# A two-layer graph-attention kernel: the last of eight units put in a new order

## The chip, the cores and the metric

One Trainium2 chip, the same program on 8 cores, each with its own 16 of the 128 examples; no core waits for another. A core has TensorE (PE, matrix products into PSUM), VectorE (DVE), ScalarE (ACT), GpSimd (POOL) and DMA queues, here started by SyncE (SP). Each engine works off its own queue of instructions in the order in which the program wrote them; semaphores order the engines among each other. The metric is the device time of the slowest core in microseconds. The profile shows core 7, the slowest (225.7 us; the others 225.1 to 225.6).

## The reference, cut to what matters

```python
# x (128,128,384), adj (128,128,128); L = 2 layers, H = 384
h = x
for l in range(2):
    m_left, m_right = h @ W_left[l].T, h @ W_right[l].T
    u_left, u_right = (h @ m_left^T) / sqrt(H), (h @ m_right^T) / sqrt(H)       # per example
    u = u_left * adj_tri + u_left * diag_mask + u_right * swapaxes(adj_tri)
    e = exp(u) * adj
    attention = e / (sum(e, axis=2) + 1e-10)
    h_lin = h @ W_lin[l].T + b_lin[l]
    ctx = attention @ h_lin
    h = relu((ctx - mean) / (std(ddof=1) + 1e-3) * ln_a[l] + ln_b[l])
out = layernorm(x + h, eps=1e-5)
```

## The kernel before

A core's 16 examples ("batches") are taken in quads of four. A **unit** is one layer of one quad, so there are eight: (layer, quad) = (0,0), (0,1), (0,2), (1,0), (0,3), (1,1), (1,2), (1,3). Unit 7 is `LAST`; unit 6 before it is called `v` in the code, unit 7 `u`. Both are layer 1, whose result goes to the output.

All products are made in three passes of rounded 32-bit numbers: every operand X is split into X_hi (ACT rounds it) and X_lo (DVE or POOL: X - X_hi), and PE adds hi*hi, hi*lo and lo*hi (`three_passes`, L431). So behind each product come two steps before its result can be an operand.

The steps of a unit:
- **Side products** `sides(u, k)` (L450): W_left or W_right times h, three chunks of 128, so nine matmuls, into a bank of `ps_r`. In unit 7 they are done for two batches at a time (256 columns): k = 0 to 5 for batches 0 and 1, 6 to 11 for 2 and 3. ACT copies (`sides_high`, g_hi), DVE subtracts (`sides_low`, g_lo, L794).
- **Linear map** `linear(u, b)` (L483): nine matmuls of 384 columns for one batch; DVE adds the bias (`linear_sum`, L805), ACT makes lin_hi (L635), POOL lin_lo (L1150). In unit 7 batch 3 the bias is two more matmuls with `bias_hi`, `bias_lo` and DVE makes lin_lo (`linear_low_last`, L811, as for batch 2).
- **Scores** `scores(u, b)` (L497) into `ps_u`, needing g_hi and g_lo. Then softmax's parts: DVE `select_scores` (L820), `mask_scores` (L828), ACT `exponentials` (L644), DVE `attention` (L835), ACT `attention_high` (p_hi, L653), DVE `attention_low` (p_lo, L843). In unit 7 they run for batches 0 and 1 together, then batch 2 and batch 3 each alone.
- **Context** `context(u, b)` (L513): three matmuls into bank b % 2 of `ps_c`. In unit 6 ACT copies it to `y` (`take_context`, L665), and the bank is free again. In unit 7 nothing is copied: what follows reads PSUM.
- **Layer norm**: DVE statistics (`layer_stats` L855, `layer_moments` L861, L866), POOL's square root (`deviation`, L1161), DVE `layer_den`, `layer_scale`, `layer_bias` (L875, L882, L889). Then one of two paths. *POOL's path*: ACT `normalise` (L693), POOL `scale_a` (L1172) and `shift_b` (L1177). *DVE's path*: `scale_a` (L911) and `affine` (L919). `by_gpsimd` (L87) says which batch takes which.
- **Residual and output norm**: `add_residual` on DVE (relu and add in one, L933) or, for unit 7's batches 0 and 1, `relu_out` on ACT (L684) and `add_residual` on POOL (L1184). Then DVE `output_stats` (L941), `output_moments`, `output_variance`, POOL's power (`output_rstd`, L1167), DVE `output_bias` (L961), and the final scaling: ACT `output_norm` (L671) for unit 6, and for unit 7 `end_norm` on ACT (L677) or DVE (L967). SP stores unit 6 as one 768 KB transfer and unit 7's batches one by one (L425).

Units 0 to 6 come from loops; for unit 7 each engine's order is written out by hand. The banks of `ps_r` are handed out round robin over four: `RING_ORDER_LAST` lists the users of unit 7 in order, and a user waits until the one four places before it has been read out by DVE (`wait_bank`, L436). The order of unit 7's part, as PE has it, with unit 6's contexts between:

```python
            for k in range(NG):                      # NG = 6; unit 6's contexts 0, 1 | 2 | 3 after k = 0, 1, 2
                sides(LAST, k)
                for b in context_after(LAST - 1, k):
                    context(LAST - 1, b)
```

then linear map 0, scores 0 and 1, linear map 1, side products 6 to 11 with context(7,0), context(7,1) and linear map 2 behind the second, third and fourth of them, scores 2 and 3 (their last chunk together at the end), linear map 3, context(7,2), context(7,3).

Of the kernel before, what the change touches and what calls it, by code (L numbers as in the profile page):

```python
# [26 lines left out]
QB = 4  # L27


def gnn_attention_resnorm_kernel(nc, x_nat, x0_t, x_t, adj_pair, w0_blocks, w1_side, w_lin_t, rows, cols, out):  # L30
# [106 lines left out]
    with ctx:  # L137
# [292 lines left out]
        def _(pe):  # L430
# [52 lines left out]
            def linear(u, b):  # L483
# [73 lines left out]
            for b in context_after(LAST - 1, -1):  # L557
                context(LAST - 1, b)
            for k in range(NG):
                sides(LAST, k)  # L560
                for b in context_after(LAST - 1, k):
                    context(LAST - 1, b)
            linear(LAST, 0)
            scores(LAST, 0)
            scores(LAST, 1)
            linear(LAST, 1)
            for k in range(NG, 2 * NG):
                sides(LAST, k)
                if k == NG + 1:
                    context(LAST, 0)  # L570
                if k == NG + 2:
                    context(LAST, 1)
                if k == NG + 3:
                    linear(LAST, 2)
            for b in (2, 3):
                scores(LAST, b, range(HC - 1))
            for b in (2, 3):
                scores(LAST, b, range(HC - 1, HC))
            linear(LAST, 3)
            context(LAST, 2)  # L580
            context(LAST, 3)

        @block.scalar
        def _(act):
# [158 lines left out]
            linear_high(LAST, 0)
            exponentials(LAST, 0)
            attention_high(LAST, 0)
            for k in range(NG, 2 * NG):
                sides_high(LAST, k)
                if k == NG:
                    linear_high(LAST, 1)
                if k == NG + 1:  # L750
                    bias_high()
                if k == NG + 3:
                    normalise(LAST, 0)
# [543 lines left out]
```

## Time and profile before

| | us |
|---|---|
| median of 3 runs (lowest, highest) | 227.99 (227.7, 228.71) |
| the profiled execution: its own time | 227.42 |
| its span, core 7 | 225.7 |
| PE busy | 209.5 (93%) |
| DVE busy | 163.3 (72%) |
| ACT busy | 112.6 (50%) |
| POOL busy | 110.8 (49%) |

The span runs from the first to the last instruction of the core; 1.7 us of the execution's time lie outside it. PE's matmuls overlap by pipelining, so what one costs is the distance between two starts and not the duration shown. The bracket at the end of a row is the idle time of that engine ahead of it and what ended it. "x2" is two instructions in one row with their joint time. PEclk is TensorE's granted clock as a share of its higher level, 2.4 GHz.

### The profile page before, as it was taken

What the parts mean: (1) busy time and instruction counts of PE and PEld (TensorE: products, weight loads), DVE (VectorE), ACT (ScalarE), POOL (GpSimd) and SP (SyncE); (2) the same over time, 40 slices, a digit from 0 to 9 for tenths busy, and PEclk for the clock granted to TensorE, in tenths of its full rate; (3) what the DMA queues carried; (4) which work ended last, traced back from release to release, by engine and by line L of the source; (5) the groups of instructions that cost most, each with busy time, mean ns of one, the idle gap of its engine ahead of it and who ended that gap; (6) DMA issues with size and microseconds to landing.
All of it is one profiled execution on the core that took longest, in us unless ns stands there. A gap on an engine that the chain in (4) does not pass through costs nothing.

```text
span 225.7 us, 3337 instructions; the slowest of 8 cores (225.1 to 225.7 us)
## 1 busy us (share of the span) xinstructions
PE 209.5 (93%) x1176; PEld 186.3 (83%) x1176; DVE 163.3 (72%) x365; ACT 112.6 (50%) x209; POOL 110.8 (49%) x115
## 2 busy tenths in 40 slices
PE   7899999999999999999999999999999988999700
PEld 2588998899889988899889978899889978989600
DVE  2566877379644885388779946488789967999794
ACT  4448625431539225623586138933586158442752
POOL 2006956461524513451369553461369434787682
PEclk9999999999999999999999999999999999999975
DMA  6998840200233002410331005600310181200042
GB/s 149 283 299 262 231 150 0 96 1 0 72 81 130 0 26 64 130 63 9 81 85 64 0 0 151 131 0 12 79 52 1 31 250 56 85 3 0 0 174 105
DMA packets 11248, 19.22 MB, mean 85 GB/s; under 512 B 1760, under 2 KB 8800, under 8 KB 11232
## 3 DMA queue, kind: packets, MB, share of 16 engines
q1 hardware_dynamic: 10944, 18.62, 28.3%
q10 hardware_dynamic: 288, 0.39, 0.7%
q8 instruction: 9, 0.15, 0.3%
q14 instruction: 7, 0.06, 0.1%
HBM read 12.72 MB, written 3.15 MB: 70 GB/s over the span
## 4 chain that ended last, share of the span: by engine, by line
PE 72%; DVE 14%; ACT 4%; issue 3%; DMA 3%; POOL 2%; POOLq 0%; SPq 0%; DVEq 0%; ACTq 0%
PE ps_r L434 16%; PE ps_r L433 16%; PE ps_r L432 16%; PE ps_u L432 4%; PE ps_u L434 4%; PE ps_u L433 4%; DMA h<-x_t 3%; PE ps_c L432 2%; PE ps_c L434 2%; PE ps_c L433 2%; DVE y L919 2%; PE ps_r L474 2%; PE ps_r L468 2%; PE ps_r L471 2%; DVE y L933 2%
## 5 line engine op out<-in xcount | busy, mean ns | idle before, releaser
L794 DVE TENSOR_TENSOR g_lo<-ps_r,g_hi 128x512 fp32r<-128x512 f32 (+1 forms) x54 | 33.5, 627 | 33.6 <-ACT g_hi L625 33.4
L1150 POOL TENSOR_TENSOR lin_lo<-lin,lin_hi 128x384 fp32r<-128x384 f32 x30 | 30.5, 1031 | 47.6 <-ACT lin_hi L635 47.6
L434 PE MATMUL ps_r<-h_hi,ws_lo 128*128 128x512 f32 (+1 forms) x144 | 52.6, 365 | 0.0
L433 PE MATMUL ps_r<-h_lo,ws_hi 128*128 128x512 f32 (+1 forms) x144 | 52.6, 365 | 0.0
L432 PE MATMUL ps_r<-h_hi,ws_hi 128*128 128x512 f32 (+1 forms) x144 | 52.4, 364 | 0.0
L625 ACT ACTIVATE g_hi<-ps_r 128x512 fp32r<-128x512 f32 (+1 forms) x54 | 29.3, 548 | 27.4 <-PE ps_r L434 21.7
L1145 POOL TENSOR_TENSOR h_lo<-h,h_hi 128x512 fp32r<-128x512 f32 x21 | 29.3, 1407 | 20.5 <-ACT h_hi L594 20.5
L635 ACT ACTIVATE lin_hi<-lin 128x384 fp32r<-128x384 f32 x31 | 15.5, 523 | 34.6 <-DVE lin L805 34.6
L434 PE MATMUL ps_r<-wl_hi,h_lo 128*128 128x384 f32 x96 | 32.3, 336 | 0.0
L433 PE MATMUL ps_r<-wl_lo,h_hi 128*128 128x384 f32 x96 | 32.3, 336 | 0.0
L432 PE MATMUL ps_r<-wl_hi,h_hi 128*128 128x384 f32 x96 | 32.3, 336 | 0.0
L434 PEld LDWEIGHTS ps_r<-h_hi,ws_lo 128*128 128x128 f32 x144 | 27.0, 188 | 4.5
L432 PEld LDWEIGHTS ps_r<-h_hi,ws_hi 128*128 128x128 f32 x144 | 27.1, 188 | 3.7
L433 PEld LDWEIGHTS ps_r<-h_lo,ws_hi 128*128 128x128 f32 x144 | 27.1, 188 | 3.6
L432 PE MATMUL ps_u<-g_hi,h_hi 128*128 128x256 f32 x96 | 26.9, 281 | 1.0 <-DVE g_lo L794 1.0
L433 PE MATMUL ps_u<-g_lo,h_hi 128*128 128x256 f32 x96 | 26.6, 278 | 0.0
L434 PE MATMUL ps_u<-g_hi,h_lo 128*128 128x256 f32 x96 | 26.6, 277 | 0.0
L432 PEld LDWEIGHTS ps_u<-g_hi,h_hi 128*128 128x128 f32 x96 | 18.1, 188 | 1.4 <-DVE g_lo L794 1.2
L432 PEld LDWEIGHTS ps_r<-wl_hi,h_hi 128*128 128x128 f32 x96 | 18.0, 188 | 0.1
L433 PEld LDWEIGHTS ps_r<-wl_lo,h_hi 128*128 128x128 f32 x96 | 18.0, 188 | 0.1
L433 PEld LDWEIGHTS ps_u<-g_lo,h_hi 128*128 128x128 f32 x96 | 18.0, 188 | 0.0
L434 PEld LDWEIGHTS ps_u<-g_hi,h_lo 128*128 128x128 f32 x96 | 18.0, 188 | 0.0
(98 smaller groups left out, 383.0 us busy)
## 6 DMA issues: line engine op xcount, KB each, us to landing
h<-z_t SPq DMA_DIRECT2D x64, 48.0 KB, 1.9
h<-x_t SPq DMA_DIRECT2D x3, 768.0 KB, 8.2
x_res<-x_nat SPq DMA_DIRECT2D x3, 768.0 KB, 5.9
out<-y SPq DMA_DIRECT2D x3, 768.0 KB, 4.1
y<-w_lin_t SPq DMA_DIRECT2D x2, 576.0 KB, 7.7
masks<-adj_pair SPq DMA_DIRECT2D x4, 256.0 KB, 3.3
adj_nat<-adj_pair SPq DMA_DIRECT2D x4, 256.0 KB, 3.8
h<-x_t SPq DMA_DIRECT2D x3, 256.0 KB, 6.0
```

The costliest lines, as they stand in the source:

```text
L432: pe.matmul(out_ap, a_hi, b_hi, start=first, stop=False)
L433: pe.matmul(out_ap, a_hi, b_lo, start=False, stop=False)
L434: return pe.matmul(out_ap, a_lo, b_hi, start=False, stop=last)
L468: pe.matmul(o, a_hi, b_hi, start=c == 0, stop=False)
L471: pe.matmul(o, a_lo, b_hi, start=False, stop=False)
L474: last = pe.matmul(o, a_hi, b_lo, start=False, stop=c == HC - 1)
L625: nc.scalar.activation(g_hi[:, m, bs.start:bs.stop, side * S:(side + 1) * S], group_bank(u, k, bs), ACT.Copy).then_inc(g_hi_done, 1)
L635: nc.scalar.activation(lin_hi[u % 2][:, b, 0:H], lin_sum(u, b), ACT.Copy).then_inc(lin_hi_done, 1)
L794: nc.vector.tensor_tensor(g_lo[at], group_bank(u, k, bs), g_hi[at].bitcast(fp32), ALU.subtract).then_inc(g_lo_done, 1)
L919: nc.vector.scalar_tensor_tensor(y[n][:, b, 0:H], y[n][:, b, 0:H], k_ln[n][:, b:b + 1], b_row, ALU.mult, ALU.add).then_inc(affine_done, 1)
L1145: nc.gpsimd.tensor_tensor(split_chunk(h_lo, u, c), h32_chunk(u, c), split_chunk(h_hi, u, c).bitcast(fp32), ALU.subtract).then_inc(h_lo_don ...
L1150: nc.gpsimd.tensor_tensor(lin_lo[u % 2][:, b, 0:H], lin32[:, b, :], lin_hi[u % 2][:, b, 0:H].bitcast(fp32), ALU.subtract).then_inc(lin_lo_ ...
```

## The change

Only unit 7's part of each queue is rewritten, apart from two steps that leave it.

- PE: side product 1 goes ahead of unit 6's contexts 0 and 1, and contexts 2 and 3 each come one side product later. Context(7,0), context(7,1) and linear map 2 stand behind side products 8, 9 and 11. Scores 2 and 3 are whole. Context(7,2) stands between the second and third chunk of linear map 3. The ring's order follows.
- Batch 2 of unit 7 leaves POOL's path for DVE's (`by_gpsimd`). Both of its DVE steps and those of batch 3 now write back to the context's PSUM bank; `y` is first written by the residual.
- The end order of batches is 0, 1, 2, 3 (was 0, 1, 3, 2): ACT scales 0, 1, 2 and DVE 3 (was 2).
- `bias_high` and `bias_low` are done in unit 1.
- ACT, DVE and POOL have new orders throughout unit 7. Among them: ACT copies unit 6's context 0 ahead of its first g_hi copy; it does g_hi 7 to 11 in a row and normalises batches 0 and 1 after them; unit 5's output norms 1 to 3 stand later; the softmax of batch 2 is no longer side by side with batch 3's; on DVE `output_stats(7,0)` stands ahead of `mask_scores` of batch 3.

```diff
-        return layer(u) == 1 and b in {LAST: (0, 1, 2), LAST - 1: (1, 2, 3)}.get(u, (0, 1))
+        return layer(u) == 1 and b in {LAST: (0, 1), LAST - 1: (1, 2, 3)}.get(u, (0, 1))
...
-    RING_ORDER_LAST = ([("g", k) for k in range(NG)] + [("l", 0), ("l", 1)] + [("g", k) for k in range(NG, NG + 4)]
-                       + [("l", 2)] + [("g", k) for k in range(NG + 4, 2 * NG)] + [("l", 3)])
+    RING_ORDER_LAST = ([("g", k) for k in range(0, 6)]
+                       + [("l", 0), ("l", 1)]
+                       + [("g", k) for k in range(6, 12)]
+                       + [("l", 2), ("l", 3)])
...
-        END_ORDER = [0, 1, 3, 2]
-        ACT_ENDS, DVE_ENDS = [0, 1, 3], [2]
+        END_ORDER = [0, 1, 2, 3]
+        ACT_ENDS, DVE_ENDS = [0, 1, 2], [3]
...
-        POOL_RES, DVE_RES = [0, 1], [3, 2]
+        POOL_RES, DVE_RES = [0, 1], [2, 3]
...
             def bias_high():
-
+                act.wait_ge(tab_loaded, 16)
                 nc.scalar.activation(bias_hi[:, :], b_lin[1], ACT.Copy).then_inc(bias_hi_done, 1)
...
                 attention_high(u, 0)
+                if u == 1:
+                    bias_high()
...
-                    nc.vector.scalar_tensor_tensor(y[n][:, b, 0:H], context_of(u, b, slice(0, H)), mv[n][:, b, 0:1], a_row,
-                                                   ALU.subtract, ALU.mult).then_inc(scale_a_done, 1)
+                    nc.vector.scalar_tensor_tensor(context_of(u, b, slice(0, H)), context_of(u, b, slice(0, H)),
+                                                   mv[n][:, b, 0:1], a_row, ALU.subtract, ALU.mult).then_inc(scale_a_done, 1)
...
-                    nc.vector.scalar_tensor_tensor(y[n][:, b, 0:H], y[n][:, b, 0:H], k_ln[n][:, b:b + 1], b_row,
-                                                   ALU.mult, ALU.add).then_inc(affine_done, 1)
+                    nc.vector.scalar_tensor_tensor(context_of(u, b, slice(0, H)), context_of(u, b, slice(0, H)),
+                                                   k_ln[n][:, b:b + 1], b_row, ALU.mult, ALU.add).then_inc(affine_done, 1)
...
-                    nc.vector.scalar_tensor_tensor(y[n][:, b, 0:H], y[n][:, b, 0:H], 0.0, residual(u)[:, b, :],
+                    nc.vector.scalar_tensor_tensor(y[n][:, b, 0:H], context_of(u, b, slice(0, H)), 0.0, residual(u)[:, b, :],
                                                    ALU.max, ALU.add).then_inc(res_done, 1)
...
+            linear(u, 3, range(HC - 1))
+            context(u, 2)
+            linear(u, 3, range(HC - 1, HC))
+            context(u, 3)
```

Three places show the new orders. First ACT at the start of unit 7, from unit 5's output norm 0 on (L671, after L681): y<-ps_c is a copy of a context of unit 6, g_hi one of a side product. Before:

```order
L671 ACTIVATE y<-y,nb_o,rstd_o 128x384
L635 ACTIVATE lin_hi<-lin 128x384 x2
L625 ACTIVATE g_hi<-ps_r 128x2x128
L671 ACTIVATE y<-y,nb_o,rstd_o 128x384
L665 ACTIVATE y<-ps_c 128x385 x2
L625 ACTIVATE g_hi<-ps_r 128x2x128
L671 ACTIVATE y<-y,nb_o,rstd_o 128x384
L665 ACTIVATE y<-ps_c 128x385
```

After:

```order
L681 ACTIVATE y<-y,nb_o,rstd_o 128x384
L645 ACTIVATE lin_hi<-lin 128x384 x2
L675 ACTIVATE y<-ps_c 128x385
L635 ACTIVATE g_hi<-ps_r 128x2x128
L675 ACTIVATE y<-ps_c 128x385
L635 ACTIVATE g_hi<-ps_r 128x2x128 x2
L675 ACTIVATE y<-ps_c 128x385
```

The copies of contexts 0 and 1 have moved ahead of unit 5's output norms, and the first ahead of g_hi 0.

Second, PE at the end of the program, around linear map 3's third and last chunk; the rows into ps_c are contexts (7,2) and (7,3), those with row_mean the bias. Before:

```order
L432 MATMUL ps_r<-wl_hi,h_hi 128x384
L433 MATMUL ps_r<-wl_lo,h_hi 128x384
L434 MATMUL ps_r<-wl_hi,h_lo 128x384
L493 MATMUL ps_r<-bias_hi,row_mean 128x384
L494 MATMUL ps_r<-bias_lo,row_mean 128x384
L531 MATMUL ps_c<-lin_hi,p_hi 128x386
L536 MATMUL ps_c<-lin_lo,p_hi 128x386
L538 MATMUL ps_c<-lin_hi,p_lo 128x386
```

After:

```order
L536 MATMUL ps_c<-lin_hi,p_hi 128x386
L541 MATMUL ps_c<-lin_lo,p_hi 128x386
L543 MATMUL ps_c<-lin_hi,p_lo 128x386
L434 MATMUL ps_r<-wl_hi,h_hi 128x384
L435 MATMUL ps_r<-wl_lo,h_hi 128x384
L436 MATMUL ps_r<-wl_hi,h_lo 128x384
L498 MATMUL ps_r<-bias_hi,row_mean 128x384
L499 MATMUL ps_r<-bias_lo,row_mean 128x384
L536 MATMUL ps_c<-lin_hi,p_hi 128x386
L541 MATMUL ps_c<-lin_lo,p_hi 128x386
```

Context(7,2) has moved five matmuls forward, into linear map 3.

Third, DVE in the last unit's softmax of batches 2 and 3 and behind it. ps_u rows are the softmax, stat_o is output statistics, stat is layer statistics, y and ps_c rows with row_tab are scale_a and affine, with h_0 the residual. Before, from both masks on:

```order
L828 TENSOR_TENSOR ps_u<-ps_u,masks 128x128 x2
L835 TENSOR_TENSOR ps_u<-ps_u,masks 128x128 x2
L843 TENSOR_TENSOR p_lo<-ps_u,p_hi 128x128 x2
L941 BN_STATS stat_o<-y 128x6
L811 TENSOR_TENSOR lin_lo<-ps_r,lin_hi 128x384
L948 BN_AGGR mv_o<-stat_o 128x2
L855 BN_STATS stat<-ps_c 128x6
...
L919 SCALAR_TENSOR_TENSOR y<-y,k_ln,row_tab 128x384
L955 TENSOR_SCALAR var_o<-mv_o 128x1
L933 SCALAR_TENSOR_TENSOR y<-y,h_0 128x384
L941 BN_STATS stat_o<-y 128x6
```

After, from batch 2's p_lo on:

```order
L862 TENSOR_TENSOR p_lo<-ps_u,p_hi 128x128
L960 BN_STATS stat_o<-y 128x6
L847 TENSOR_TENSOR ps_u<-ps_u,masks 128x128
L967 BN_AGGR mv_o<-stat_o 128x2
L874 BN_STATS stat<-ps_c 128x6
L854 TENSOR_TENSOR ps_u<-ps_u,masks 128x128
L880 BN_AGGR mv<-stat 128x2
L885 TENSOR_SCALAR eps_s<-ps_c 128x1
L930 SCALAR_TENSOR_TENSOR ps_c<-ps_c,mv,row_tab 128x384
L830 TENSOR_TENSOR lin_lo<-ps_r,lin_hi 128x384
L862 TENSOR_TENSOR p_lo<-ps_u,p_hi 128x128
```

Batch 3's mask, its adjacency product, lin_lo and p_lo now have batch 0's output statistics and batch 2's layer statistics, moments and scale_a between them; affine and residual of both batches read PSUM.

## Rows read from the trace of the kernel before

**Rows 1.** Busy time by engine in one stretch of unit 7
```profile
197.80:207.60 9.80, 9.41 (x71) 9.03 (x71) 9.32 (x31) 3.96 (x10) 7.79 (x9) 1.00 0.01 2
```

The columns of rows 1: stretch in us, its length, busy us (instructions) of PE, PEld, DVE, ACT and POOL, PEclk, DMA share, GB/s.

**Rows 2.** PE in order of time: start, us, line, operation, [idle before <-releaser]
```profile
183.68 0.42 PE L531 MATMUL ps_c<-lin_hi,p_hi 128*128 128x386 f32 x1 [0.69 <-issue]
...
184.43 0.44 PE L538 MATMUL ps_c<-lin_hi,p_lo 128*128 128x386 f32 x1 [0.16 <-DVE p_lo L843]
...
187.17 0.44 PE L432 MATMUL ps_c<-lin_hi,p_hi 128*128 128x386 f32 x1 [0.70 <-ACT y L665]
...
192.58 0.34 PE L432 MATMUL ps_r<-wl_hi,h_hi 128*128 128x384 f32 x1
...
194.17 0.28 PE L432 MATMUL ps_u<-g_hi,h_hi 128*128 128x256 f32 x1
...
202.28 0.34 PE L531 MATMUL ps_c<-lin_hi,p_hi 128*128 128x386 f32 x1
...
202.82 0.28 PE L432 MATMUL ps_r<-h_hi,ws_hi 128*128 128x256 f32 x1
...
203.88 0.34 PE L432 MATMUL ps_r<-wl_hi,h_hi 128*128 128x384 f32 x1
...
210.14 0.39 PE L432 MATMUL ps_u<-g_hi,h_hi 128*128 128x256 f32 x1 [1.03 <-DVE g_lo L794]
...
214.59 0.33 PE L538 MATMUL ps_c<-lin_hi,p_lo 128*128 128x386 f32 x1
```

**Rows 3.** DVE in order of time, same columns
```profile
198.59 0.42 DVE L828 TENSOR_TENSOR ps_u<-ps_u,masks 128x256 f32<-128x256 f32 x1
...
202.32 0.41 DVE L794 TENSOR_TENSOR g_lo<-ps_r,g_hi 128x256 fp32r<-128x256 f32 x1
...
207.79 0.86 DVE L889 SCALAR_TENSOR_TENSOR nb_ln<-mv,k_ln 128x1 f32<-128x1 f32 x1
...
216.15 0.61 DVE L911 SCALAR_TENSOR_TENSOR y<-ps_c,mv,row_tab 128x384 f32<-128x384 f32 x1
...
217.50 0.93 DVE L919 SCALAR_TENSOR_TENSOR y<-y,k_ln,row_tab 128x384 f32<-128x384 f32 x1
...
218.53 1.17 DVE L933 SCALAR_TENSOR_TENSOR y<-y,h 128x384 f32<-128x384 f32 x1
...
220.42 0.54 DVE L933 SCALAR_TENSOR_TENSOR y<-y,h 128x384 f32<-128x384 f32 x1
...
222.63 0.48 DVE L967 TENSOR_SCALAR y<-y,mv_o,rstd_o 128x384 f32<-128x384 f32 x1 [0.66 <-POOL rstd_o L1167]
```

**Rows 4.** POOL in order of time
```profile
185.48 1.84 POOL L1150 TENSOR_TENSOR lin_lo<-lin,lin_hi 128x384 fp32r<-128x384 f32 x2 [2.77 <-ACT lin_hi L635]
...
207.62 1.01 POOL L1177 TENSOR_TENSOR y<-y,row_tab 128x384 f32<-128x384 f32 x1
...
218.09 1.19 POOL L1177 TENSOR_TENSOR y<-y,row_tab 128x384 f32<-128x384 f32 x1
```

**Rows 5.** ACT in order of time
```profile
185.77 0.37 ACT L625 ACTIVATE g_hi<-ps_r 128x256 fp32r<-128x256 f32 x1
...
186.63 0.86 ACT L665 ACTIVATE y<-ps_c 128x385 f32<-128x385 f32 x2
...
208.69 0.67 ACT L693 ACTIVATE y<-ps_c,nb_ln,k_ln 128x384 f32<-128x384 f32 x1 [1.58 <-DVE nb_ln L889]
```

**Rows 6.** Unit 1: p_hi on ACT, POOL's next h_lo, the tables' load
```profile
33.24 0.60 ACT L653 ACTIVATE p_hi<-ps_u 128x512 fp32r<-128x512 f32 x1 [0.77 <-DVE ps_u L835]
...
42.18 1.29 POOL L1145 TENSOR_TENSOR h_lo<-h,h_hi 128x512 fp32r<-128x512 f32 x1 [2.11 <-ACT h_hi L594]
...
23.14 0.43 SPq L402 DMA_DIRECT2D row_tab<-rows x1
...
row_tab<-rows SPq DMA_DIRECT2D x1, 576.0 KB, 7.3
```

**Rows 7.** Stores of whole units: transfers, KB each, median us to landing
```profile
out<-y SPq DMA_DIRECT2D x3, 768.0 KB, 4.1
```

More of the change, by code:

```diff
@@ L481, in sides, with linear @@
                 last.then_inc(g_done, 1)
[L483 removed]
+            def linear(u, b, chunks=range(HC)):
                 l, s = layer(u), u % 2
@@ L554, in _ @@
                 linear(u, 3)
[L557 to L581, printed above, removed]
+            u, v = LAST, LAST - 1
+            sides(u, 0)
+            sides(u, 1)
+            context(v, 0)
+            context(v, 1)
+            sides(u, 2)
+            context(v, 2)
+            sides(u, 3)
+            context(v, 3)
+            sides(u, 4)
+            sides(u, 5)
+            linear(u, 0)
+            scores(u, 0)
+            scores(u, 1)
+            linear(u, 1)
+            sides(u, 6)
+            sides(u, 7)
+            sides(u, 8)
+            context(u, 0)
+            sides(u, 9)
+            context(u, 1)
+            sides(u, 10)
+            sides(u, 11)
+            linear(u, 2)
+            scores(u, 2)
+            scores(u, 3)
+            linear(u, 3, range(HC - 1))
+            context(u, 2)
+            linear(u, 3, range(HC - 1, HC))
+            context(u, 3)
         @block.scalar
@@ L743, in _ @@
[L743 to L753, printed above, removed]
-                if k == NG + 4:
-                    normalise(LAST, 1)
-            linear_high(LAST, 2)
@@ L757, in _ @@
-            relu_out(0)
-            exponentials(LAST, 1)
-            exponentials(LAST, 2)
-            attention_high(LAST, 1)
-            attention_high(LAST, 2)
-            relu_out(1)
-            linear_high(LAST, 3)
-            output_norm(LAST - 1, range(QB))
-            normalise(LAST, 2)
-            for b in ACT_ENDS:
-                end_norm(b)
+            u, v = LAST, LAST - 1
+            take_context(v, 0)
+            sides_high(u, 0)
+            take_context(v, 1)
+            sides_high(u, 1)
@@ L769, in _ @@
+            output_norm(v, [1])
+            output_norm(v, [2])
+            output_norm(v, [3])
+            end_norm(0)
+            end_norm(1)
+            end_norm(2)
         @block.vector
@@ L1057, in _ @@
+            sides_low(u, 4)
+            sides_low(u, 5)
             layer_stats(v, 3)
+            linear_sum(u, 0)
+            output_stats(v, 0)
             layer_moments(v, 1)
-            sides_low(u, 3)
-            scale_a(v, [0])
             layer_den(v, 1)
-            sides_low(u, 4)
             layer_scale(v, 1)
-            affine(v, [0])
             layer_bias(v, 1)
-            sides_low(u, 5)
-            add_residual(v, [0])
-            linear_sum(u, 0)
+            select_scores(u, 0)
@@ L1111, in _ @@
-            linear_low_last(3)
             output_moments(u, 0)
             layer_stats(u, 2)
+            attention(u, 2)
+            layer_moments(u, 2)
+            scale_a(u, [2])
+            linear_low_last(3)
+            attention_low(u, 2)
+            layer_den(u, 2)
+            output_bias(v, 0)
             output_variance(u, 0)
-            layer_moments(u, 2)
+            layer_scale(u, 2)
+            affine(u, [2])
             layer_stats(u, 3)
-            layer_den(u, 2)
+            add_residual(u, [2])
```

168 lines of the change are left out of this document (93 added, 75 removed).

## The prediction

> **What bounds the kernel now.** I read the busy time by stretch first, then the last unit's instructions in order of time, engine by engine, and last the queue of stores. Until 180 us TensorE never runs dry for long; there the change alters next to nothing, so the question is the last 44 us (the profiled execution's span is 225.7 us). Between 197.8 and 207.6 us two engines are full at once: PE 9.41 of 9.80 us and DVE 9.32 [rows 1]. So an edit there has to help both. In PE's rows look at the brackets and at gaps between starts: PE stands before unit 6's context 0 (0.69 us, then its third matmul waits for p_lo until 184.43), before unit 6's context 2 (0.70, for ACT's copy of context 0), and at 210.14 (1.03, for the last g_lo) [rows 2]. The last matmul starts at 214.59 and ends at 214.92. From there to the end are 10.8 us without PE: a chain of small steps on DVE, ACT and POOL, whose last computation is DVE's at 222.63 + 0.48 = 223.1 [rows 3]; store and close take the remaining 2.6.
>
> What DVE's rows show beside that is one behaviour: an instruction whose tensors all lie in SBUF takes longer while POOL runs one. A 128x1 instruction took 0.86 from 207.79, inside POOL's 207.62 to 208.63; the residual L933 took 1.17 from 218.53, inside POOL's 218.09 to 219.28, and 0.54 at 220.42, with POOL idle [rows 3, 4]. The first is also what delays PE at 210.14: ACT's normalise waits 1.58 us for it, and a g_hi copy is behind that in ACT's queue [rows 5].
>
> **Part 1, the opening (to the start of linear map 0).** Before: 192.58. Unit of work from the rows: a side product is nine matmuls, 1.06 (202.82 to 203.88); a context 0.54 (202.28 to 202.82); linear map 1.59 (192.58 to 194.17); a batch's scores are nine matmuls of the product's size, 1.03 to 1.06 [rows 2]. Now side product 1 stands ahead of unit 6's contexts 0 and 1. Product 0 ends at 182.99 (0.69 ahead of 183.68), product 1 by 184.05; context 0 starts there, its third matmul still waits for p_lo until 184.43, so both contexts end where they did, near 185.2, with one more product done: 1.06 gained. Product 2 to 186.3. Context 2 needs ACT's copy of context 0; ACT's queue has that copy at 186.63, behind a g_hi copy from 185.77 and an output norm; now it is first, and at 0.43 (0.86 for two) ends at 186.2 [rows 5]. POOL's first lin_lo is then the later one: 185.48 + 0.92 = 186.4 [rows 4]. Context 2 starts 186.45 and not 187.17 + 1.06: 0.15 of stall where 0.86 was (0.70 plus what a cold start adds). Three more products and context 3 follow without a wait: 186.45 + 0.54 + 3 x 1.06 + 0.54 = 190.7. Linear map 0 starts at 190.7 for 192.58: **1.9 us**. What could take it back: the g_lo steps on DVE must keep up (g_lo 0 at 187.0, needed 188.6; they do by 1.5 us).
>
> **Part 2, from linear map 0 to the last context.** The same matmuls stand there, 22.3 us before (192.58 to 214.92). I walked the four queues with the durations of the rows. The places where waits decide: context(7,0), now after product 8, at 199.1, with its p_lo at 198.3: no wait. Product 10 needs g_lo 6, at 200.95, and can start at 201.3: 0.3 to spare. ACT now has all g_hi copies 7 to 11 ahead of the two normalisations, so the stall at 210.14 goes: g_lo 11 at 204.6, needed 205.7. Linear map 2 ends 205.0, scores 2 at 206.0, scores 3 at 207.05, two thirds of linear map 3 208.1. Now a **new wait**: context(7,2) needs the softmax of batch 2, and that is exp, mask, p_hi and p_lo after 206.3 with relu_out(0) and lin_lo 2 in the same queues: p_lo at 208.6. PE waits 0.2 before it and ends it near 209.05; the last third of linear map 3 and the two bias matmuls (3 x 0.176 + 2 x 0.176) run beside batch 3's mask and exp, to 209.9. Context(7,3) then waits for p_hi 3 and lin_lo 3, behind DVE's output statistics 0, layer statistics 2 and scale_a 2 (0.5 each): its matmuls run 210.95 to 212.1. Stretch 190.7 to 212.1 is 21.4: **0.9 us** gained.
>
> One collision is not decided by the rows. On DVE lin_lo 2 (both inputs SBUF) and on POOL add_residual(0) come free within 0.1 us of each other at 207.4. If POOL is first, lin_lo 2 ends a POOL instruction (1.01) later, and contexts 2 and 3 with it; the rest of the chain has 0.2 of it in hand, so it costs 0.8. If DVE is first, nothing. Neither is nearer: I take half, **-0.4**.
>
> **Part 3, from the last context to the end.** 10.8 before. The remaining chain is batch 3 on DVE: statistics, POOL's square root, scale_a, affine, residual, output statistics, POOL's power, end_norm. Before, batch 3's affine took 0.93 and its residual 1.17 against 0.54 free: 0.39 + 0.63 of waiting for POOL [rows 3, 4]. Now scale_a and affine stay in PSUM and each of the three has only one tensor in SBUF, so POOL does not hold them: **1.0 us** gained. The same instructions stand in the queue otherwise: batch 2's affine is on DVE instead of two POOL steps and an ACT step (one DVE scale_a and one affine more, 0.54 each), but they run while DVE waits for batch 3's context, at 210.3 and 212.5, or for POOL's square root. My walk has end_norm(3) at 218.8 to 219.3 and the end 2.6 later, 221.9: 9.8 for 10.8. The last store: unit 6's 768 KB takes 4.1 from issue [rows 7], issued near 215.3, so it is out before the last small store at 219.3. If cover is gone it queues.
>
> The price of PSUM operands has bounds. Reading 384 columns: L911 took 0.61 from PSUM (216.15), L933 0.54 from SBUF alone (220.42). Writing 384 columns to PSUM is in no row; the nearest is the mask, PSUM to PSUM 128x256, 0.42, against 0.41 for g_lo of that size into SBUF [rows 3]. I take 0, by that nearer pair; the upper bound is 0.07 for the read and some for the write, 0.08 each for the six instructions that now read or write there, 0.5. The Trainium skill (Perfetto Trace Analysis, Optimizing Scalar/DVE Operations) puts VectorE's access overhead at about 60 ns for SBUF and 125 for PSUM; by it six instructions would cost some 0.4 us more, an estimate from that page, where the 256-column pair differs by 0.01.
>
> **Part 4, bias_high and bias_low go to unit 1.** In the last unit they cost nothing. In unit 1 ACT reaches it at 33.84 (33.24 + 0.60); the table it waits for was issued at 23.14 and took 7.3 us, so 30.9: 3 us in hand. POOL's extra step (at most 1.3) ends in a 2.11 us idle before 42.18 [rows 6]. **0**.
>
> **Sum.** 1.9 + 0.9 - 0.4 + 1.0 = 3.4 us: span 225.7 to 222.3. The profiled execution took 227.42, below the median of the three, 227.99; against the median that is 224.6.
>
> **Rivals.** (a) The lead does not reach the end. DVE has 0.5 us of room in 9.8 [rows 1]; if its queue from unit 7's contexts on is the bound, PE's earlier start in part 2 is given back, and only the opening survives: 1.9, 226.1. For it: after 200 us my walk leaves DVE nearly no idle time. Against: the first of DVE's steps there hangs on context(7,0), which comes 1.3 us earlier too. (b) PSUM writes are dear: 0.5 more, 225.1. (c) The stores queue: output norms of unit 6 come after relu_out(1) on ACT; if that is late by 2 us, the last 192 KB stand behind the 768, +1.4: 226.0. (d) **Slower.** DVE's output_stats(7,0) is now queued ahead of mask(7,2), and it waits for POOL's scale, shift, and residual of batch 0, 1.01 to 1.19 each [rows 4], with relu_out(0) of ACT between. I have the residual at 208.5, just when DVE asks. Every microsecond later is one for mask 3, context 3 and the end; from 211.9 on the change loses. Three POOL steps each blocked once by DVE, plus normalise(7,0) held by unit 5's store (now issued near 197.1, 7 us later than before, landing 201.2, needed 203.9) would do it: 228.9.
>
> **Chances.** Forecast 0.60 (own range 223.2 to 225.8), (b) 0.10, (a) 0.17, (c) 0.06, (d) 0.07. A measurement here tells about 0.5%, 1.14 us, from no change: that is below 226.85. From (a) 0.05, from (c) 0.01 and from (d) 0.02 fall within it, 0.05 of (d) above: faster 0.87, same 0.08, slower 0.05. The range 223.0 to 226.6 takes in (a), (b), (c) and the whole collision; it leaves out (d), (a)'s worse part and a gain above 5 us, about 0.15.
>
> **What would show it.** Opening: linear map 0 starts near 190.7, no 0.70 bracket before context 2. Middle: no wait at scores 2, a short one before context(7,2), last matmul ended near 212.1 (213 with the collision). Tail: L930, L938 and L952 of unit 7 at 0.6 or less with POOL busy beside them. Wrong if output_stats(7,0) is preceded by idle time for POOL, or if linear map 2 waits for g_lo 8.

## The result, and the profile after

| | before | after |
|---|---|---|
| median (lowest, highest), 4 runs each | 228.31 (227.7, 228.71) | 225.69 (225.6, 226.01) |
| ratio, 95% interval | | 0.989 (0.9862 to 0.9918) |
| profiled execution: its own time | 227.42 | 225.72 |
| its spans by core | 225.1 to 225.7 | 224.0, 222.2, 223.8, 222.0, 221.8, 222.2, 222.3, 222.3 |

Faster by 1.1%. Cores 0 and 2 are 1.5 us behind the others, and they already are when unit 7 starts (183.03 and 182.78 us against 181.2 to 181.8). Ahead of that point the change has only the two bias steps in unit 1, and they are not the cause: kernels that leave them in unit 7 start it as late in later profiles (182.4 to 186.4 us in open_only, open_copies and psum_only, below). So the time of the slowest core mixes the change with how the program began. The work of the last unit can be read without that: from the matmul that starts it to DVE's final scaling, every core has nearly the same lengths. All rows below are of core 7, which starts unit 7 at 181.74 after and at 181.76 before.

| median of 8 cores, us | before | after | predicted after |
|---|---|---|---|
| **A** unit 7's first side product to linear map 0 | 10.81 | 9.33 | 8.94 |
| **B** linear map 0 to end of last matmul | 22.33 | 22.14 | 21.8, the collision's 0.4 in it |
| **C** last matmul to end of DVE's end_norm | 8.19 | 6.81 | 7.2 |
| sum | 41.33 | 38.28 | 37.9 |
| end_norm to end of span | 2.53 | 2.43 | 2.6 |

In B and C the cores differ by 0.04 us or less in both kernels; in A by up to 0.17 (after, two values, near 9.18 and 9.33).

TensorE after, in order of time (columns as in rows 2), the rows that answer to [rows 2]:

```profile
183.86 0.36 PE L536 MATMUL ps_c<-lin_hi,p_hi 128*128 128x386 f32 x1
...
186.75 0.41 PE L434 MATMUL ps_c<-lin_hi,p_hi 128*128 128x386 f32 x1 [0.17 <-POOL lin_lo L1170]
...
191.05 0.34 PE L434 MATMUL ps_r<-wl_hi,h_hi 128*128 128x384 f32 x1
...
202.27 0.39 PE L434 MATMUL ps_r<-h_hi,ws_hi 128*128 128x256 f32 x1 [0.54 <-DVE g_lo L813]
...
209.53 0.41 PE L536 MATMUL ps_c<-lin_hi,p_hi 128*128 128x386 f32 x1 [0.18 <-issue]
...
211.96 0.41 PE L536 MATMUL ps_c<-lin_hi,p_hi 128*128 128x386 f32 x1 [0.79 <-ACT p_hi L663]
212.54 0.45 PE L541 MATMUL ps_c<-lin_lo,p_hi 128*128 128x386 f32 x1 [0.18 <-DVE lin_lo L830]
212.83 0.35 PE L543 MATMUL ps_c<-lin_hi,p_lo 128*128 128x386 f32 x1
```

The 0.69 and 1.03 of before are gone, and 0.17 is left of the 0.70. New are 0.54 us before side product 10, which the prediction had as 0.3 us to spare, and 0.79 before the last context, which it had foreseen. DVE after:

```profile
199.40 1.17 DVE L952 SCALAR_TENSOR_TENSOR y<-y,x_res 128x384 f32<-128x384 f32 x1 [0.64 <-POOL y L1197]
200.60 0.56 DVE L960 BATCH_NORM_STATS2 stat_o<-y 128x6 f32<-128x384 f32 x1
201.08 0.55 DVE L874 BATCH_NORM_STATS2 stat<-ps_c 128x6 f32<-128x384 f32 x1
...
201.80 1.07 DVE L813 TENSOR_TENSOR g_lo<-ps_r,g_hi 128x256 fp32r<-128x256 f32 x3
...
205.65 0.15 DVE L894 SCALAR_TENSOR_TENSOR den<-sd,eps_s 128x1 f32<-128x1 f32 x1
...
206.19 0.55 DVE L908 SCALAR_TENSOR_TENSOR nb_ln<-mv,k_ln 128x1 f32<-128x1 f32 x1
...
207.14 0.72 DVE L974 TENSOR_SCALAR var_o<-mv_o 128x4 f32<-128x4 f32 x1
...
208.36 0.55 DVE L830 TENSOR_TENSOR lin_lo<-lin,lin_hi 128x384 fp32r<-128x384 f32 x1
...
209.81 0.56 DVE L960 BATCH_NORM_STATS2 stat_o<-y 128x6 f32<-128x384 f32 x1
...
211.41 0.63 DVE L930 SCALAR_TENSOR_TENSOR ps_c<-ps_c,mv,row_tab 128x384 f32<-128x384 f32 x1
...
214.18 0.54 DVE L952 SCALAR_TENSOR_TENSOR y<-ps_c,h 128x384 f32<-128x384 f32 x1
...
219.51 0.48 DVE L986 TENSOR_SCALAR y<-y,mv_o,rstd_o 128x384 f32<-128x384 f32 x1 [0.66 <-POOL rstd_o L1187]
```

POOL after:

```profile
198.27 1.02 POOL L1197 TENSOR_TENSOR y<-y,row_tab 128x384 f32<-128x384 f32 x1
199.29 0.86 POOL L1170 TENSOR_TENSOR lin_lo<-lin,lin_hi 128x384 fp32r<-128x384 f32 x1
200.11 1.18 POOL L1192 TENSOR_TENSOR y<-y,row_tab 128x384 f32<-128x384 f32 x1
...
205.72 1.01 POOL L1192 TENSOR_TENSOR y<-y,row_tab 128x384 f32<-128x384 f32 x1 [0.18 <-ACT y L703]
206.81 1.02 POOL L1197 TENSOR_TENSOR y<-y,row_tab 128x384 f32<-128x384 f32 x1
...
208.53 1.24 POOL L1204 TENSOR_TENSOR y<-y,h 128x384 f32<-128x384 f32 x1 [0.70 <-ACT y L694]
...
213.66 0.86 POOL L1204 TENSOR_TENSOR y<-y,h 128x384 f32<-128x384 f32 x1
```

How to read the 0.54: g_lo 6 is the first of the three in the row at 201.80. DVE had been idle 0.64 us for POOL's shift of unit 6's batch 2, which ends near 199.3; then the residual of that batch took 1.17, with POOL's lin_lo running beside it to 200.15; only then came unit 7's statistics and the g_lo copies. Why the shift is late can be read too, though no run changes it alone. Unit 7 starts at the same time in both kernels, but the shift ends at 199.29 for 197.43 before (196.22 + 1.21). In its new order DVE does unit 6's batch 0 (affine, residual) and g_lo 4 and 5 ahead of unit 6's last layer statistics, which start at 192.13 for 190.46; the square root of unit 6's batches 2 and 3 on POOL follows at 194.20 for 191.32.

Two more rows matter later. Den of batch 1 started at 205.65, POOL's scale of batch 0 at 205.72. And batch 2's residual at 214.18, which reads PSUM, took 0.54 inside POOL's residual of 213.66 to 214.52.

### The profile page after: what moved, and what is told of

Same layout as the page of the kernel before. It is cut to its first block, busy times and chain, and to the rows that moved or that the text cites. A ratio compares the mean times of both kernels' runs of the same rounds, so it can differ in the third digit from the quotient of the medians.

```text
span 224.0 us, 3336 instructions; the slowest of 8 cores (221.8 to 224.0 us)
## 1 busy us (share of the span) xinstructions
PE 210.1 (94%) x1176; PEld 186.9 (83%) x1176; DVE 159.4 (71%) x366; ACT 112.0 (50%) x208; POOL 106.6 (48%) x113
## 4 chain that ended last, share of the span: by engine, by line
PE 75%; DVE 13%; issue 3%; POOL 3%; ACT 3%; DMA 2%; POOLq 0%; DVEq 0%; ACTq 0%
PE ps_r L436 17%; PE ps_r L435 17%; PE ps_r L434 17%; PE ps_u L434 4%; PE ps_u L435 4%; PE ps_u L436 4%; PE ps_c L434 2%; PE ps_r L470 2%; PE ps_c L436 2%; PE ps_c L435 2%; DMA z_t<-w_blocks 2%; PE ps_r L473 2%; PE ps_r L476 2%; DVE y L952 2%; DVE stat_o L960 1%
## 5 line engine op out<-in xcount | busy, mean ns | idle before, releaser
L1170 POOL TENSOR_TENSOR lin_lo<-lin,lin_hi 128x384 fp32r<-128x384 f32 x30 | 30.0, 1013 | 48.3 <-ACT lin_hi L645 48.3
L1165 POOL TENSOR_TENSOR h_lo<-h,h_hi 128x512 fp32r<-128x512 f32 x21 | 28.2, 1353 | 20.8 <-ACT h_hi L604 20.8
```

The costliest lines, as they stand in the source:

```text
L1165: nc.gpsimd.tensor_tensor(split_chunk(h_lo, u, c), h32_chunk(u, c), split_chunk(h_hi, u, c).bitcast(fp32), ALU.subtract).then_inc(h_lo_don ...
L1170: nc.gpsimd.tensor_tensor(lin_lo[u % 2][:, b, 0:H], lin32[:, b, :], lin_hi[u % 2][:, b, 0:H].bitcast(fp32), ALU.subtract).then_inc(lin_lo_ ...
```

## The experiments

Eleven kernels and the kernel after once more, each timed in five rounds beside the kernel before, in three groups on three chips. Ratios are to the kernel before beside it; the row of after is from the first comparison. The table has A, B, C as above, medians of the eight cores.

| kernel | A | B | C | sum | ratio (95%) |
|---|---|---|---|---|---|
| before | 10.81 | 22.33 | 8.19 | 41.3 | 1 |
| after | 9.33 | 22.14 | 6.81 | 38.3 | 0.989 (0.9862 to 0.9918) |
| after_again | 9.20 | 22.14 | 6.81 | 38.2 | 0.9869 (0.9842 to 0.9896) |
| open_only | 9.33 | 26.58 | 8.19 | 44.1 | 1.0103 (1.007 to 1.0136) |
| open_copies | 9.20 | 25.13 | 8.00 | 42.3 | 1.0045 (1.0025 to 1.0065) |
| rest_only | 10.94 | 21.33 | 6.81 | 39.1 | 0.9915 (0.9887 to 0.9944) |
| res2_late | 9.19 | 23.20 | 6.80 | 39.2 | 0.9924 (0.9901 to 0.9947) |
| glo6_first | 9.33 | 22.33 | 6.80 | 38.5 | 0.9903 (0.9873 to 0.9933) |
| softmax_first | 9.34 | 22.86 | 6.98 | 39.2 | 0.9936 (0.9914 to 0.9957) |
| stats_behind | 9.27 | 22.14 | 6.81 | 38.2 | 0.9904 (0.9878 to 0.993) |
| ctx2_behind | 9.33 | 22.40 | 6.71 | 38.4 | 0.9893 (0.9871 to 0.9914) |
| psum_undo | 9.18 | 22.14 | 7.02 | 38.3 | 0.9884 (0.9857 to 0.9912) |
| psum_only | 10.94 | 22.33 | 7.28 | 40.6 | 0.9964 (0.9946 to 0.9982) |
| tail_old | 9.34 | 21.94 | 8.72 | 40.0 | 0.9937 (0.9915 to 0.9959) |

The intervals are about 0.6% wide and can't separate most of these kernels. The stage lengths can, where the cores agree to 0.04 us. What spreads the times is outside the stages: unit 7 starts between 181.2 and 186.4 us in these profiles, and a few cores end 0.9 to 2.0 us late (last section). B differs by core by 1.2 us in open_only, 0.4 in open_copies and 0.3 in softmax_first, and C by 0.2 in the last two; elsewhere both by 0.1 or less.

**The kernel after again.**

> The kernel after, unchanged, beside the others on the same chip: 2.6 us below the kernel before, with two to five of its eight cores 1.3 to 1.5 us behind the others. Theory for those: they lose it in the first 12 us of the program (slower first matmuls), in parts that the change doesn't touch; then which cores are late changes from run to run, and the kernel before shows the same 1.3 us on some cores in some runs. Rival (the change itself makes some cores late): the late cores start unit 7 at the same time as the others and lose it there.

Time 227.64 (median) against 230.66 for the kernel before; the same stages. Unit 7 starts at 182.16 to 183.71 there. On core 7, the latest, TensorE was granted on average 0.90 of its higher clock level (2.4 GHz) from 12 to 40 us, where it was 1.00 in the first profile of after. The two late cores of that first profile were granted 1.00 there too and were behind already at 12 us, with 27 and 28 matmuls recorded where the other six had 32 to 34. So the lateness comes from before unit 7, as the theory had it, in at least these two forms; what brings it about was not found.

**The opening alone**, on the kernel before.

```diff
+            sides(LAST, 0)
+            sides(LAST, 1)
+            context(LAST - 1, 0)
+            context(LAST - 1, 1)
+            sides(LAST, 2)
+            context(LAST - 1, 2)
...
+            sides(LAST, 5)
```

> The kernel before, with the new opening alone (PE: side product 1 ahead of unit 6's contexts, the others a product later; ACT, DVE and POOL in the new order up to the softmax of batches 0 and 1); everything from side product 6 on as before. Theory: linear map 0 starts at 191.0 in place of 192.6, and the end comes 1.5 us earlier (0.6%). Rival (VectorE bounds what follows, the lead is given back): linear map 0 at 191.0 but last matmul at 214.9 as before, gain 0 to 0.5 us.

Neither: A was won, B got 4.2 us longer, and the kernel is slower than before by 1%. Rows of core 4, TensorE, DVE and ACT:

```profile
212.82 0.58 PE L432 MATMUL ps_u<-g_hi,h_hi 128*128 128x256 f32 x1 [2.95 <-DVE g_lo L804]
```

```profile
200.82 1.23 DVE L943 SCALAR_TENSOR_TENSOR y<-y,x_res 128x384 f32<-128x384 f32 x1 [0.64 <-POOL y L1187]
...
203.82 1.28 DVE L943 SCALAR_TENSOR_TENSOR y<-y,x_res 128x384 f32<-128x384 f32 x1 [0.85 <-POOL y L1187]
...
209.30 0.96 DVE L885 SCALAR_TENSOR_TENSOR den<-sd,eps_s 128x1 f32<-128x1 f32 x1 [0.20 <-POOL sd L1171]
...
210.49 0.84 DVE L899 SCALAR_TENSOR_TENSOR nb_ln<-mv,k_ln 128x1 f32<-128x1 f32 x1
```

```profile
211.37 0.67 ACT L698 ACTIVATE y<-ps_c,nb_ln,k_ln 128x384 f32<-128x384 f32 x1 [2.61 <-DVE nb_ln L899]
211.94 0.37 ACT L630 ACTIVATE g_hi<-ps_r 128x256 fp32r<-128x256 f32 x1
```

The lead reached TensorE but not unit 6's norm steps on POOL: measured from unit 7's first matmul, its shift of batch 2 ends at 17.4 us for 15.7 in the kernel before. DVE's queue, in the old order, then stands twice for them (0.64, 0.85), and the 1.03 us that TensorE lost at 210.14 before [rows 2] became 2.95: the same chain of g_hi behind a normalise behind two small DVE steps, which started inside POOL's scale (209.24 to 210.25) and shift (210.32 to 211.31).

**The copies ahead**, on open_only.

```diff
                 if k == NG + 4:
-                    normalise(LAST, 1)
+            normalise(LAST, 1)
...
+            sides_low(u, NG + 4)
+            sides_low(u, NG + 5)
             linear_sum(u, 2)
```

> The run with the new opening alone, which lost 2.8 us, with the copies of side products 10 and 11 (g_hi on ScalarE, g_lo on VectorE) ahead of batch 1's norm steps, as the kernel after has them. Theory (TensorE's 2.94 us before the last scores came from a g_hi queued behind normalise(7,1), which waits for small VectorE steps held by GpSimd): linear map 0 to the last matmul takes 22.5 to 23.5 in place of 26.6, the kernel is 0.5 to 1.5 us faster than the kernel before. Rival (VectorE's waits for unit 6's shifts set it): 25 or more.

B is 25.1: the wait before the last scores is gone, but 2.58 us stand before context(7,2) for p_hi. The copies were one part (1.45 us); the softmax behind the same small steps is the other. The rival's number (25 or more) held, its reason only in part: it named DVE's waits for unit 6's shifts.

**The rest alone**: the kernel after with the old opening.

> The kernel after with the opening of the kernel before (side products 0 to 5, unit 6's contexts and what belongs to them on all engines); the later orders and the PSUM forms stay. Theory (gains add up): linear map 0 at 192.6, stretch from there to the last matmul 22.1, tail 9.1, so 1.9 us (0.8%) faster than the kernel before. Rival (the new middle only works with the lead): the middle stretch gets longer than 22.3 and the gain over the kernel before is 1.2 or less. If the middle has slack that the lead cost, the stretch is 21.5 or less and the gain 2.5.

The third case: B is 21.33, 1.0 us shorter than before and 0.81 shorter than in the kernel after. TensorE has no wait before side product 10 there, and from linear map 2 on the lengths are those of after (8.70 and 8.69). DVE's wait for the same shift is 0.18 there (core 7), and the shift ends 15.8 us behind unit 7's first matmul for 17.6 in the kernel after. So of 1.48 us won in A by the opening, 0.81 is given back before linear map 2.

**Winning the wait back, first try**: the residual later.

```diff
-            add_residual(v, [2])
-            output_stats(v, 2)
             layer_stats(u, 0)
...
             sides_low(u, 8)
+            add_residual(v, [2])
+            output_stats(v, 2)
```

> The kernel after, with two of VectorE's instructions moved: add_residual(6,2) and output_stats(6,2) stand behind the g_lo copies 6 to 8 in place of ahead of unit 7's layer statistics 0. With the old opening the stretch from linear map 0 to the last matmul was 21.3, in the kernel after 22.1, and TensorE's only extra wait is the 0.54 ahead of side product 10, for a g_lo. Theory (that g_lo is late because VectorE stands 0.64 waiting for unit 6's shift on GpSimd and then takes 1.17 for the residual): the wait goes, linear map 0 to linear map 2 takes 12.6 in place of 13.45, and the time is 0.8 us (0.35%) less. Rival (the residual's time only moves, VectorE has no room in this stretch): the wait comes back before scores 2 or context(7,2), gain under 0.3.

Linear map 0 to 2 took 12.63 for 13.45, as the theory had it, and the part behind it 10.57 for 8.69. DVE now idled 1.42 us for context(7,0), where it had done the residual.

**Second try**: only g_lo 6 into DVE's idle time.

```diff
+            sides_low(u, 6)
             add_residual(v, [2])
...
-            sides_low(u, 6)
             sides_low(u, 7)
```

> The kernel after, with one of VectorE's instructions moved: g_lo 6 stands ahead of add_residual(6,2) in place of behind layer_moments(7,0). Its g_hi is ready (ScalarE's copy starts 197.56) and VectorE stands idle 0.64 us there. With the residual moved back instead, TensorE's wait before side product 10 went (12.64 in place of 13.45 from linear map 0 to linear map 2), but VectorE then idled 1.42 us and the next part took 10.57 for 8.69. Theory (what counts is that VectorE's idle time is filled): 12.64 from linear map 0 to 2, and VectorE's later steps 0.3 us earlier, so that linear map 2 to the last matmul takes 9.2: together 0.3 us less. Rival (VectorE's queue from 200 us on sets the end, TensorE's gain is given back whole): 9.5, no gain.

12.64 again, then 9.69 for 8.69: all given back and 0.2 more, so the rival is nearer. What these rows of core 0 (DVE, POOL, TensorE) show is the likely cause:

```profile
206.67 0.88 DVE L894 SCALAR_TENSOR_TENSOR den<-sd,eps_s 128x1 f32<-128x1 f32 x1
...
207.94 0.70 DVE L908 SCALAR_TENSOR_TENSOR nb_ln<-mv,k_ln 128x1 f32<-128x1 f32 x1
```

```profile
206.52 1.01 POOL L1192 TENSOR_TENSOR y<-y,row_tab 128x384 f32<-128x384 f32 x1
207.61 1.02 POOL L1197 TENSOR_TENSOR y<-y,row_tab 128x384 f32<-128x384 f32 x1
```

```profile
211.09 0.41 PE L536 MATMUL ps_c<-lin_hi,p_hi 128*128 128x386 f32 x1 [1.20 <-ACT p_hi L663]
```

TensorE earlier makes g_hi 11 earlier, so ACT's normalise(7,0) is earlier, so POOL's scale starts before den of batch 1 and holds it for its own length: 0.88 for 0.15. In the kernel after den was 0.07 us ahead of the scale. The same row reads 0.88 in res2_late and 0.89 in softmax_first, and 0.15 in after, rest_only, stats_behind and ctx2_behind: the stretch from linear map 2 to the last matmul is 9.69 to 10.57 in the three kernels with the hold and 8.69 to 8.95 in the four without. Behind den and nb_ln stand normalise(7,1), lin_hi 2 and exp 2 in ACT's queue, and with them context(7,2).

**Third try**: glo6_first with the softmax ahead.

```diff
-            output_moments(v, 0)
...
-            output_variance(v, 0)
             select_scores(u, 1)
...
             mask_scores(u, 2)
+            output_moments(v, 0)
+            output_variance(v, 0)
             attention(u, 2)
+            output_stats(u, 0)
...
-            relu_out(0)
             exponentials(u, 1)
+            relu_out(0)
...
+            attention_high(u, 2)
             linear_high(u, 3)
```

> glo6_first, and the softmax of batches 2 and 3 put ahead of all that nobody waits for: on VectorE unit 6's output moments and variance (0.36 and 0.72 us) go behind batch 3's mask, output_stats(7,0) and layer_stats(7,2) behind batch 3's adjacency product; on ScalarE exp 2 goes ahead of relu_out(0) and p_hi 3 ahead of lin_hi 3. Theory (these stand between linear map 2 and context(7,2) and (7,3)): linear map 2 to the last matmul 8.3 to 8.5 after a linear map 0 to 2 of 12.64, so the last matmul is 1.0 to 1.2 us earlier than in the kernel after; tail the same, 6.8; time 0.45% less. Rival (the steps moved only shift into the tail): last matmul 1.0 earlier and tail 7.5 or more, gain under 0.4.

Linear map 2 to the last matmul took 10.22, worse than glo6_first. TensorE waited 1.1 before context(7,2), where den was held again, and 0.90 more inside context(7,3) for lin_lo 3. On core 7 lin_lo 3 ends 1.5 us later behind the start of linear map 2 than in the kernel after: 0.9 of it is there by p_lo 2 already, and 0.6 comes from unit 6's output moments and variance, which now stand between p_lo 2 and lin_lo 3. Both theories miss.

**Batch 0's statistics behind the mask.**

```diff
-            output_stats(u, 0)
             mask_scores(u, 2)
+            output_stats(u, 0)
```

> The kernel after, with VectorE's output_stats(7,0) behind batch 3's mask in place of ahead of it. It waits for GpSimd's residual of batch 0, which ends 209.77 where the statistics start 209.81. Theory (the residual is ready just in time, the order costs the 0.47 us of the statistics at most): exp 3, p_hi 3 and context(7,3) come 0.3 to 0.5 us earlier, the time is 0.2 to 0.4 us less or the same. Rival (the wait for GpSimd was the price of the new order, as in the slower case of the prediction): 0.8 us or more less.

No difference in any stage (mask 3 was 0.6 us earlier, but its product with the adjacency stayed behind batch 2's statistics). So the place of these statistics costs nothing.

**Context(7,2) behind linear map 3.**

```diff
-            linear(u, 3, range(HC - 1))
+            linear(u, 3)
             context(u, 2)
-            linear(u, 3, range(HC - 1, HC))
```

> The kernel after, with context(7,2) behind the whole of linear map 3 in place of between its second and third chunk. Theory (inside, it lets batch 2's layer statistics start 0.9 us earlier, which stand ahead of batch 3's adjacency product on VectorE): context(7,2) ends 0.7 us later, linear map 2 to the last matmul 9.1 in place of 8.69, tail 6.8 to 7.2, so 0.4 to 0.8 us slower. Rival (the last matmul waits for lin_hi 3 after the bias matmuls anyway, and these now come 0.7 earlier): the same or up to 0.3 faster.

B is 0.26 longer and C 0.10 shorter: 0.16 us is what the context inside the map is worth, less than the theory had.

**PSUM taken back.** Four operands in three lines (six instructions), as in the change's diff read backwards.

> The kernel after, with one thing taken back: on VectorE's path scale_a and affine write y in SBUF again and the residual reads y (six instructions, three for batch 2 and three for batch 3). Theory (the PSUM forms are what shortened the tail): batch 2's affine and residual run beside POOL's scale, shift and residual of batch 1 and take 0.9 to 1.2 us each for 0.55; batch 3 follows in VectorE's queue, so the tail from last matmul to span end is 10.1 in place of 9.1 on an undisturbed core, and the time is 1.0 us (0.4%) longer. Rival (the tail got shorter by its order alone, as batch 3's steps now run with POOL idle): at most 0.3 us longer. Second rival (PSUM access is dear): 0.3 us shorter.

C is 7.02 for 6.81: the first rival. Rows of core 1, DVE: batch 2's residual was held by POOL's residual (214.35 to 215.22). Batch 3's steps were not held; POOL has only two of its 128x1 powers beside them (from 217.61).

```profile
213.87 0.62 DVE L938 SCALAR_TENSOR_TENSOR y<-y,k_ln,row_tab 128x384 f32<-128x384 f32 x1
...
214.88 0.76 DVE L952 SCALAR_TENSOR_TENSOR y<-y,h 128x384 f32<-128x384 f32 x1
...
217.46 0.62 DVE L938 SCALAR_TENSOR_TENSOR y<-y,k_ln,row_tab 128x384 f32<-128x384 f32 x1
...
218.19 0.56 DVE L952 SCALAR_TENSOR_TENSOR y<-y,h 128x384 f32<-128x384 f32 x1
```

**PSUM alone**, for batch 3 on the kernel before.

> The kernel before, with one thing of the change: batch 3's scale_a and affine of unit 7 write back to PSUM and its residual reads PSUM (three instructions). By the prediction: affine and residual take 0.6 and 0.55 beside GpSimd in place of 0.93 and 1.17, so the tail is 1.0 us shorter and the time 0.4% less. After the run with the PSUM forms taken back from the changed kernel (tail 9.4 for 9.1) the rival is that what batch 3 gains is then spent waiting for batch 2, whose residual on VectorE comes behind it and needs GpSimd's last shift: gain 0 to 0.3 us.

C is 7.28 for 8.19, 0.91 less: near the prediction's 1.0, and the rival falls. Rows of core 6, DVE; POOL's scale and shift ran beside them at 218.67 and 219.75, 1.00 and 0.99 long, 2.1 and 3.2 us behind the last matmul as in the kernel before:

```profile
219.15 0.62 DVE L919 SCALAR_TENSOR_TENSOR ps_c<-ps_c,k_ln,row_tab 128x384 f32<-128x384 f32 x1
...
219.88 0.56 DVE L934 SCALAR_TENSOR_TENSOR y<-ps_c,h 128x384 f32<-128x384 f32 x1
```

They answer to 0.93 and 1.17 in [rows 3].

**The old tail** on the kernel after.

```diff
-LAST: (0, 1)
+LAST: (0, 1, 2)
...
-        END_ORDER = [0, 1, 2, 3]
+        END_ORDER = [0, 1, 3, 2]
...
             output_norm(v, [3])
+            normalise(u, 2)
...
+            scale_a(u, 2)
+            shift_b(u, 2)
```

> The kernel after, with batch 2 of unit 7 back on GpSimd's path (ScalarE's normalise, scale and shift on GpSimd) and the tail in the order 0, 1, 3, 2; batch 3 stays in PSUM; everything up to the last matmul as in the kernel after. Theory (the tail is shorter because GpSimd's two long steps of batch 2 left the end of the chain): the tail from last matmul to span end goes from 9.1 back to 10.3 or more, the time is 1.2 us or more longer (0.5%). Rival (PSUM and not the order made the tail): the tail stays within 0.4 of 9.1.

C is 8.72 for 6.81, B 0.20 shorter: the theory's side, and more than it asked. On core 6 ACT took up normalise(7,2) only at 217.54, behind unit 6's four output norms (215.13 to 217.6) though nb_ln was ready at 215.63, and POOL's scale and shift ended at 220.34. So part of the 1.9 us is ACT's queue and not POOL's path. The run itself doesn't divide them, but psum_only has the same tail with the old orders ahead of it, and C is 7.28 there: 0.5 above the kernel after. The other 1.4 come with the new orders around the old tail.

## Why the prediction was right, and where not

**Part 1, 1.9 us.** Measured 1.48 (A). TensorE's 0.70 wait went and product 1 fell into the time before the contexts. Mis-sized was context(6,2)'s start: 186.75 for 186.45. POOL's first lin_lo began at 185.59, 0.1 later than I took it, and took 1.01 for 0.92; TensorE started 0.15 behind its end for 0.05. The last 0.08 is the slower restart after a wait: the second matmul started 0.25 behind the first, where it is 0.18 in the context before without a wait. I had taken that off for the old wait and not put it on for the new one.

**Part 2, 0.9 less 0.4.** This step failed. Measured 0.19 (B). It said "product 10 needs g_lo 6, at 200.95, and can start at 201.3: 0.3 to spare"; TensorE waited 0.54 by the bracket and lost 0.81 by the starts. g_lo 6 was ready at 202.15, 11.1 us behind the start of linear map 0, where my walk had 10.25. It had not counted in full what stands ahead: DVE idle 0.64 for unit 6's shift, and a residual of 1.17 for 0.54 beside POOL's lin_lo. That these two make the wait is shown by res2_late and glo6_first, which move them or fill the idle time: linear map 0 to 2 falls to 12.63 and 12.64, near my 12.7. The same step missed how tight the kernel is there: with the old opening B is 21.33, so the later orders by themselves are worth 1.0 in B, and the opening takes 0.8 of it back. The collision at 207.4 that I halved was won by DVE: lin_lo 2 at 208.36 took 0.55 and POOL's residual 1.24. The waits at contexts 2 and 3 came as foreseen (0.18 for 0.2; context(7,3) 211.96 to 213.18 for 210.95 to 212.1, by the delay from above).

**Part 3, 1.0.** Measured 1.38 in C. The mechanism is shown on the kernel before: PSUM operands alone are worth 0.91 there. The sum of 0.39 + 0.63 had one slip: it compared the affine with 0.54, and with nothing beside it that step takes 0.62 (psum_undo, 217.46), so 0.31 + 0.63 = 0.94. In the kernel after it is no longer what does most of it, since PSUM taken back costs 0.21 and the new orders without it have 7.02 for 8.19: with batch 2 off POOL's path there is no scale or shift left on POOL beside batch 3's steps. Two remedies for one wait; I counted the first and took the second for neutral ("the same instructions stand in the queue otherwise").

**PSUM's price, taken as 0.** Affine wrote PSUM in 0.63 and SBUF in 0.62, scale_a 0.63 and 0.62, the residual read PSUM in 0.54 and SBUF in 0.56 with POOL idle. So 0.04 us at most for six instructions; from the start of batch 3's affine to that of its residual are 0.74 us with PSUM and 0.73 without; the 0.4 worked out from the Trainium skill's overheads (Perfetto Trace Analysis, Optimizing Scalar/DVE Operations) does not show in these instruction times.

**Part 4, 0.** Unit 7 starts at 181.74 for 181.76 on core 7. A slip of mine: the row of p_hi at 33.24 is unit 0's. In the kernel after unit 1's p_hi ends at 57.4 and bias_high runs from 57.27, when the table had long landed, so the step had more room than I gave it; bias_lo runs at 61.00, and POOL still stands idle 5.2 us before its next h_lo.

**Sum.** 3.4 predicted, 3.05 measured by stages: 1.48 + 0.19 + 1.38. The time of 225.69 against 224.6 is further off by the late start of some cores, which the median of the slowest core carries. Rival (a), the lead given back, is half true: 0.81 of 1.48, and the new orders paid for it. Rival (d)'s wait did not come: POOL's residual of batch 0 ended at 209.77, and output_stats(7,0) started at 209.81 with no idle time ahead of it. (b) fell. (c) did not show in the first profile (2.43 us behind end_norm for 2.53), but in six later ones some cores ended late in the last wait for a store (last section), and that stays open. That the sum came so near is in part luck: of the 0.7 missing in part 2, 0.4 is covered by the collision that cost nothing, and part 3 gave 0.38 more than forecast.

**Left open.** That POOL's scale holding den is the cause of the loss in glo6_first rests on three kernels whose rows agree with it; a kernel that puts batch 1's moments and den ahead of g_lo 10, and might then keep the 0.8 us, was not tried. Nor was one that moves only unit 6's last layer statistics forward on DVE, which would test why its shift comes late. No version here beats the kernel after by more than the measurement can tell.

## What to carry to other kernels

An engine that is made earlier can lose its lead again if the queues around it are not put in the matching order: the opening alone made this kernel 1% slower, the rest of the change alone 0.85% faster, both together 1.1 to 1.3%. Before moving a step forward, ask what its result will trigger on the other engine, and which short instruction will then stand beside a long one. Where two remedies act on the same wait, price each with the other already in place.

When the slowest of eight cores varies more than the edit is worth, compare lengths between two instructions inside one core: here these repeat to 0.04 us in most kernels, where times spread by 1%.

## What was not expected of the hardware

A DVE instruction of 128x1 with two inputs in SBUF takes up to 0.96 us for 0.15 when it starts inside one of POOL's of 128x384, and in the kernel after den escaped that by 0.07 us. The prediction's words, that an instruction whose tensors all lie in SBUF takes longer while POOL runs one, are too wide: the statistics of y at 200.60 took 0.56 inside POOL's scale of 200.11 to 201.29, as long as with POOL idle (0.55 at 193.42). Nor is the hold only for two-tensor steps: var_o, one 128x4 tensor and constants, took 0.72 at 207.14 beside POOL's shift, and 0.15 at 209.04 in glo6_first when POOL was idle. The same step on 128x1 took 0.14 at 218.35 in the kernel before, inside POOL's shift of [rows 4]. The Trainium skill (SBUF — State Buffer, Who interferes with whom) has VectorE instructions with at most one SBUF input free of this outside its two-port modes, and names tensor_scalar as one that can enter them. The statistics agree with the first half, and the 128x4 row with the second.

In some profiles a few cores, always even-numbered ones, end 0.9 to 2.0 us later after the same last instruction. In after_again, SyncE's last wait on core 2 and on core 1:

```profile
SPq L139 <- DMA out<-y: 3.2, 1, 3.2
```

```profile
SPq L139 <- DMA out<-y: 1.6, 1, 1.6
```

The engines' chain is the same on both, and DVE's last step ends at 221.23 and 220.90; the spans end at 225.2 and 223.2. The profile shows no bytes moved after 222.9 on core 2 and after 222.6 on core 1, so the extra time is not transfers queued behind one another, as rival (c) had it. The late ends appeared in after_again, psum_undo, res2_late, stats_behind, glo6_first and softmax_first, not in the kernels with a longer tail, and not in the first profile of after, in rest_only or in ctx2_behind, whose tails are as short. What it hangs on was not found.
